# Turning the last unit's head sums on TensorE, joining in pieces of four products, inverting the other sums one by one

### What does this kernel compute?

```python
# attention with a bias by distance: B, T, D = 4, 1024, 128; 16 heads of 8
att = einsum('bhqd,bhkd->bhqk', q, k) / sqrt(8) + bias
o = einsum('bhqk,bhkd->bhqd', softmax(att, -1), v)
x = x + ga * (o.transpose(0, 2, 1, 3).reshape(b, t, d) @ Wo.T)
...
# attention of the causal block (batch and rows as the kernel's inputs give them)
scores = where(causal, einsum('bhqd,bhkd->bhqk', q, k), neg)
ctx = einsum('bhqk,bhkd->bhqd', softmax(scores, -1), v)
hidden = resid + (ctx.transpose(0, 2, 1, 3).reshape(b, s, d) @ o_w + o_b)
```

### What was edited?

Six things, in both attentions unless one is named.

1. The last unit's sums no longer go through DRAM. PE transposes them out of `osb` (`turn`, four transposes for each half), DVE inverts the 16 columns of weight sums and multiplies (`scale_turned`), PE turns the result back with four products against the identity (`back`), into rows 96 to 127, and DVE copies it into `num` (`keep_back`). The two stores of the last unit are gone. Batch 3's other 96 rows (three units) still go through DRAM, but a unit earlier: SP loads their sums at step 492 (304 in the causal case).
2. A join is made in two pieces of four products, in one of four banks; every piece has its own add and its own statistics (`late_turn`, `add_rows`, `measure_rows`). Nine late turns are put at steps of the last unit (`LATE_AT`), three follow it.
3. The reciprocal of 384 columns is replaced by single ones of 128. In the causal case they stand in front of items 379, 385 and 392 of the list of maxima (steps 273, 278 and 283). In the biased case all four follow the last maximum.
4. So in the biased case the whole of writing the inverses back and spreading them (batches 0 to 2 too) moves behind the last maximum; SP does it after the fourth reciprocal.
5. In the causal case the spread inverses have a place of their own (`a.low`), and SP spreads three at step 290.
6. The output bias is added by POOL at the beginning of the causal attention, instead of by DVE in its last unit.

Of the diff, the core:

```diff
+    LAST = (NU - 1) * NQ_
+    FETCH_STEP = (NU - 3) * NQ_ + (LAG + 2) * NPAIR
+    LAST_FETCH = max(last_step + 1, LAST + LAG * NPAIR)
+    if causal:
+        INVERT_AT = {min(x for s in range(FETCH_STEP + 5 + 5 * b, len(STEPS)) for x in STEPS[s]): b for b in range(B - 1)}
+        OUT_STEP, SPREAD_STEP = FETCH_STEP + 20, FETCH_STEP + 22
+        LATE_AT = {LAST + 1: ("join", 0, 0), LAST + 3: ("join", 0, 1), LAST + 5: ("join", 1, 0), LAST + 7: ("join", 1, 1),
+                   LAST + 9: ("join", 2, 0), LAST + 11: ("join", 2, 1), LAST + 13: ("turn", 3, 0), LAST + 16: ("back", 3, 0),
+                   LAST + 19: ("join", 3, 0)}
+    else:
+        INVERT_AT = {}
+        LATE_AT = {LAST + 17: ("join", 0, 0), LAST + 19: ("join", 0, 1), LAST + 21: ("join", 1, 0), LAST + 23: ("turn", 3, 0),
+                   LAST + 25: ("join", 1, 1), LAST + 26: ("back", 3, 0), LAST + 28: ("join", 2, 0), LAST + 30: ("join", 2, 1),
+                   LAST + 31: ("join", 3, 0)}
+    LATE_TURNS = [LATE_AT[s] for s in sorted(LATE_AT)] + [("turn", 3, 1), ("back", 3, 1), ("join", 3, 1)]
...
+    KEPT = (NG - 1) * HG * HD
...
+                    if s == LAST_FETCH:
+                        for half in range(2):
+                            sp.wait_ge(stored[half], (NU - 1) * HG * 16)
+                        sums_in(B - 1)
+                        if causal:
+                            num_load(B - 1)
...
+                sp.wait_ge(inverted, B)
+                for b in range(B - 1 if causal else 0, B):
+                    sums_out(b)
+                sp.wait_ge(few_out, B * 16)
+                if not causal:
+                    sp.wait_ge(pv_done, (NU - 1) * NP_)
+                    for b in range(B - 1):
+                        spread(b)
+                    sp.wait_ge(num_ready, 1)
+                    num_load(B - 1)
+                    sp.wait_ge(num_ready, 2)
                 spread(B - 1)
...
+                def late_turn(kind, b, half):
+                    y = place[kind, b, half]
+                    if y == 0:
+                        pe.wait_ge(a_read, len(ITEMS))
+                    elif y >= 4:
+                        pe.wait_ge(late_read, y - 3)
+                    if kind == "turn":
+                        pe.wait_ge(o_copied, 2 * (NU - 1) + half + 1)
+                    elif kind == "back":
+                        pe.wait_ge(late_read, place["turn", b, half] + 1)
+                    else:
+                        pe.wait_ge(num_ready, b + 1)
+                        if b == B - 1:
+                            pe.wait_ge(late_read, place["back", b, half] + 1)
+                        pe.wait_ge(*((wo_in, 16) if causal else (wo_ready, 1)))
+                    for t in range(HB):
...
+                def scale_turned(half):
+                    bank = filled(place["turn", B - 1, half]).rearrange("p (n d) -> p n d", d=32)
+                    nc.vector.reciprocal(inv[:], bank[:, :, HD]).then_inc(inv_ready, 1)
+                    dve.wait_ge(inv_ready, half + 1)
+                    nc.vector.tensor_tensor(turned[:], bank[:, :, 0:HD], inv[:].unsqueeze(2).broadcast_to([P, HB * HG, HD]),
+                                            ALU.mult).then_inc(late_read, 1)
+                def keep_back(half):
+                    y = place["back", B - 1, half]
+                    filled(y)
+                    nc.vector.tensor_copy(num[KEPT:P, B - 1, half * CH:(half + 1) * CH], k.ps[KEPT:P, A_BANK + y % 4, :]).then_inc(late_read, 1)
                 dve.wait_ge(wo_in, 16)
+                if causal:
+                    weigh_sums(0)
+                    weigh_sums(1)
+                    weigh_sums(2)
+                    add_rows(0, 0)
+                    add_rows(0, 1)
+                    add_rows(1, 0)
+                    invert(3)
+                    add_rows(1, 1)
...
+                else:
+                    for b in range(B):
+                        invert(b)
                     nc.vector.tensor_tensor(wo, wo, k.row[:, 1, :, :], ALU.mult).then_inc(wo_ready, 1)
+                    weigh_sums(0)
...
+                add_rows(3, 0)
+                scale_turned(1)
+                measure_rows(3, 0)
+                keep_back(1)
+                add_rows(3, 1)
+                measure_rows(3, 1)
```

More of the change, by code:

```diff
@@ L1224, in flip @@
                                      near_flat[:, f * CH:(f + 1) * CH], start=True, stop=True).then_inc(flipped, 1)
[L1226 to L1232, removed]
[L1233 to L1235 removed]
+                def late_turn(kind, b, half):
[14 more added lines that the diff above has]
+                    for t in range(HB):
+                        q = half * HB + t
+                        out = k.ps[:, A_BANK + y % 4, t * P:(t + 1) * P]
+                        if kind == "turn":
+                            ins = nc.tensor.transpose(out, osb[:, q * P:(q + 1) * P], k.cst[:, C_ID:C_ID + P])
+                        elif kind == "back":
+                            ins = nc.tensor.matmul(k.ps[KEPT:P, A_BANK + y % 4, t * P:(t + 1) * P],
+                                                   turned[:, t * HG:(t + 1) * HG, :].rearrange("p j d -> p (j d)"),
+                                                   k.cst[:, C_ID:C_ID + P], start=True, stop=True)
+                        else:
+                            ins = nc.tensor.matmul(out, num[:, b, q * P:(q + 1) * P], wo[:, b, :], start=True, stop=True)
+                    ins.then_inc(late_filled, 1)
                 for x in range(BEFORE_FIRST):
@@ L1258, in _, with invert @@
                             value_turn(NU - 1, n, part)
-                join_turn(B - 1)
+                for turn in LATE_TURNS[len(LATE_AT):]:
+                    late_turn(*turn)
             @block.vector
             def _(dve):
+                def invert(b):
+                    rows = few[0:KEPT if b == B - 1 else P, b, :]
+                    dve.wait_ge(few_in[b], 16)
+                    nc.vector.reciprocal(rows, rows).then_inc(inverted, 1)
                 first.vector(dve)
@@ new lines, in filled, with add_rows @@
+                def filled(y):
+                    dve.wait_ge(late_filled, y + 1)
+                    return k.ps[:, A_BANK + y % 4, :]
+                def add_rows(b, half):
+                    y = place["join", b, half]
+                    bank = filled(y)
+                    if causal:
+                        dve.wait_ge(ob_added, B)
+                    rows = a.dst[:, b * TB + half * HB:b * TB + (half + 1) * HB, :]
+                    nc.vector.tensor_tensor(rows, rows, bank.rearrange("p (t d) -> p t d", d=D), ALU.add).then_inc(late_read, 1)
@@ new lines, in measure_rows @@
+                def measure_rows(b, half):
+                    dve.wait_ge(late_read, place["join", b, half] + 1)
+                    measure(nc, k, a.dst, range(b * TB + half * HB, b * TB + (half + 1) * HB))
+                def scale_turned(half):
[4 more added lines that the diff above has]
+                                            ALU.mult).then_inc(late_read, 1)
@@ L1404, in _ @@
                 values(0)
+                if causal:
+                    for b in range(B):
+                        rows = a.dst[:, b * TB:(b + 1) * TB, :]
+                        nc.gpsimd.tensor_tensor(rows, rows, a.ob[:].broadcast_to([P, TB, D]), ALU.add).then_inc(ob_added, 1)
                 if FLIPS:
```

138 lines of the change are left out of this document (68 added, 70 removed).

### What does the profiler show before the change?

One profiled execution on the slowest core, in us unless ns is written; L12 is line 12 of the kernel. 1 busy time (PEld: TensorE's weight loads), 2 busy tenths in 40 slices (PEclk: granted clock), 3 DMA queues, 4 the chain that ended last, 5 costly groups with the idle time before them and its releaser, 6 DMA issues. The chain is left out here.

```text
span 2048.9 us, 41993 instructions
## 1 busy us (share of the span) xinstructions
PE 1670.4 (82%) x15555; PEld 802.4 (39%) x15556; DVE 1533.4 (75%) x2698; ACT 1175.9 (57%) x2162; POOL 836.3 (41%) x1060
## 2 busy tenths in 40 slices
PE   5799999997899999999999817799999986401991
PEld 2666666664233333332332314333333332401771
DVE  5768788876899999999999566788888884540224
ACT  2322222225699898998988724587777774300332
POOL 1100000005488878878777714121212111074454
PEclk8789999998999999999999957799999998555996
DMA  2186000004101001011121015111111131112445
GB/s 81 63 136 92 0 0 0 0 0 138 38 21 37 20 22 36 21 22 28 30 60 31 16 30 160 30 39 38 38 38 33 33 85 39 44 48 58 133 131 144
DMA packets 96026, 103.06 MB, mean 50 GB/s; under 512 B 28289, under 2 KB 62801, under 8 KB 95345
## 3 DMA queue, kind: packets, MB, share of 16 engines
q1 hardware_dynamic: 91760, 92.33, 19.1%
q0 software_dynamic: 4096, 8.43, 1.2%
HBM read 63.65 MB, written 36.80 MB: 49 GB/s over the span
## 5 line engine op out<-in xcount | busy, mean ns | idle before, releaser
L1279 DVE TENSOR_REDUCE ba_at_top<-ps 128x2 f32<-128x1024 f32 x512 | 588.9, 1218 | 19.8 <-PE ps L1166 17.7
L1353 ACT ACTIVATE ba_at_ring<-ps 128x512 f32<-128x512 f32 x1024 | 556.8, 597 | 66.4 <-PE ps L1192 53.1
L1399 POOL TENSOR_TENSOR ba_at_ring<-ba_at_ring,rb_near 128x256 f32<-128x256 f32 (+2 forms) x640 | 485.1, 786 | 149.1 <-ACT ba_at_ring L1353 142.7
L1279 DVE TENSOR_REDUCE ca_at_top<-ps 128x2 f32<-128x1024 f32 (+3 forms) x384 | 348.6, 954 | 73.1 <-PE ps L1176 35.0
L1353 ACT ACTIVATE ca_at_ring<-ps 128x512 f32<-128x512 f32 (+1 forms) x640 | 318.7, 553 | 110.0 <-PE ps L1192 108.1
L1192 PE MATMUL ps<-qop,kop 49*128 49x512 bf16 (+3 forms) x1792 | 321.1, 367 | 34.2 <-DMA qop<-ca_at_negm 8.5
L1211 PE MATMUL ps<-ba_at_ring,ba_at_low 128*32 128x256 f32 (+1 forms) x4864 | 328.0, 356 | 12.1 <-ACT ba_at_osb L1340 9.9
L1166 PE MATMUL ps<-kop,qop 48*128 48x512 bf16 (+3 forms) x1792 | 314.5, 366 | 26.3 <-DVE ca_at_top L1279 10.6
L1389 POOL TENSOR_SCALAR_AFFINE_SELECT ca_at_ring<-ca_at_ring 128x512 f32<-128x512 f32 x128 | 81.1, 646 | 372.3 <-ACT ca_at_ring L1353 372.2
L520 ACT ACTIVATE gm_sg<-ps,gm_bias 128x512 f32<-128x512 f32 x128 | 87.9, 687 | 235.5 <-PE ps L460 235.5
L1192 PEld LDWEIGHTS ps<-qop,kop 49*128 49x128 bf16 x1792 | 81.5, 93 | 350.5 <-ACT ba_at_ring L1353 186.3
(11 more groups left out here) (310 smaller groups left out, 1723.7 us busy)
## 6 DMA issues: line engine op xcount, KB each, us to landing
cs_fc<-in_fc_w SPq DMA_DIRECT2D x32, 256.0 KB
qk_parts<-ba_at_ring SPq DMA_DIRECT2D x24, 256.0 KB, 3.7
qop<-qk_parts SPq DMA_DIRECT2D x64, 96.0 KB
kop<-qk_parts SPq DMA_DIRECT2D x64, 96.0 KB
qk_parts<-ca_at_ring SPq DMA_DIRECT2D x24, 256.0 KB, 3.8
hT<-head_sums SPq DMA_DIRECT2D x10, 512.0 KB, 4.9
ex_xi<-expert_rows_in SPq DMA_DIRECT2D x16, 258.0 KB, 3.0
expert_rows_in<-gm_zero SPq DMA_DIRECT2D x1, 4096.0 KB
```

What stands on the lines that cost most here:

```text
L1279: nc.vector.tensor_reduce(top[:, k0 // CH, half, :, pair, i % HB], k.ps[:, slot:slot + 2, 0:k1 - k0], AX.X, ALU.max).then_inc(a_read, 1)
L1353: nc.scalar.activation(ring[:, ring_of(u, n) * HG + t % HG, 0:width(n)], k.ps[:, B_BANK + bank_of(u, t), 0:width(n)], ACT.Exp).then_inc(ex ...
L1399: ins = nc.gpsimd.tensor_tensor(w, w, a.near[:, u % NG * HG + j, lo - (i - 1) * P:hi - (i - 1) * P], ALU.mult)
```

### How long did it take before?

| | us |
|---|---|
| median of 3 runs | 2051.49 (2051.22 to 2051.5) |
| the profiled execution, its device time | 2050.58 |
| its span, first to last instruction | 2048.9 |
| around the span | 1.7 |

### Faster or slower?

The edit saved 1.0% of the run time.

The changed kernel takes 2029.64 us (median; 2024.89 to 2032.02) against 2051.35 for the kernel before beside it: a ratio of 0.9895, interval 0.9874 to 0.9916. The forecast was 2032.0, and 2031.0 for a profiled execution; the profiled one took 2029.17, span 2026.1.

A forecast was written before the change was run, and what follows sets the result against it. The exposed stretch behind each attention, where dependent transfers leave engines idle, was taken as the bound. Causal -15.6 and biased -4.0 gave -19.6 from 2050.58: 2031.0 profiled, 2032 median (2025 to 2039; eight in ten 2021 to 2043).

The forecast's parts named there:

- Tails: Behind each attention's last copy: an on-chip chain of 6.7 us replaces round trips, gaining 14.6 us causal and 14.0 biased.
- Biased last unit: Biased attention's last unit: writes and spreads move ahead of the first join, PE stands 10.2 us; net +11.7 (9 to 16).
- hidden: Rival, biased last unit: SP's chain is done when PE reaches step 497, so no 10.2 us wait; 2021 us, chance 0.12.
- Biased inversions: Biased reciprocals moved behind the last maximum, no longer between maxima: -1.7 us (1.0 to 2.5).
- Causal inversions: Causal reciprocals split into single ones, removing PE's wait and slow clock behind the block: -4.0 us (1 to 5.2).
- I give back 0.6 for each of those two: Causal inversions: the first two single reciprocals delay maxima, costing 0.6 us each of the gain.
- Causal last unit: Causal attention's last unit: nine late turns replace three joins, with an early first-join wait; +3.0 us (1.5 to 6).
- some 2 us of slow steps more: Causal last unit: PE's waits around the first turn bring a low clock, costing some 2 us as the upper half.
- clock stays low longer: Rival, both last units: PE's slow clock persists after the first joins' waits, spreads at 7.6 us; 2042 us, chance 0.18.
- What is free: POOL's bias adds, 11.3 us, fit in a 16.90 us wait; DVE's adds, fewer stores, semaphores and small tiles cost nothing visible.
- The sum: Both attentions together: causal -15.6 and biased -4.0 give -19.6 us, 2031.0 for the profiled execution, 2032 for the median.
- slower: Rival, biased last unit: transfers at loaded prices make PE's wait at step 497 pass 29.8 us; 2052 or more, chance 0.04.

The follow-up runs named there:

- e1: Changed kernel with the biased attention's join pieces moved later, the first from step 17 to step 24 of the last unit: 2018.2 us, ratio 0.9843 to the kernel before.
- e3: Changed kernel with the biased sums of batches 0 to 2 inverted early, one at a time, then written and spread: 2023.03 us, ratio 0.9877 to the kernel before.
- e5: Changed kernel with the causal inversions of batches 0 to 2 back in one block before the last unit's first maximum: 2033.46 us, ratio 0.9935 to the kernel before.
- e2: Changed kernel with the causal first join piece at step 5 of the last unit in place of step 1: 2024.08 us, ratio 0.9883 to the kernel before.
- e6: Changed kernel with early single inversions in the biased attention and the causal first join piece at step 5: 2016.43 us, ratio 0.984 to the kernel before.
- e10: Changed kernel with the biased attention's three 512 KB loads issued 14 steps later, behind a small write: 2028.55 us, ratio 0.9889 to the kernel before.
- e4: Changed kernel with batch 3's sums again through DRAM after the last copy, in both attentions: 2049.02 us, ratio 0.9997 to the kernel before.
- e8: Changed kernel with whole joins in place of pieces for batches 0 to 2, causal attention only: 2027.65 us, ratio 0.9892 to the kernel before.

### Why was the prediction right, point by point?

**Tails.** Forecast 6.7 us from the end of the copy to the last statistic (5.6 at full clock to 7.8); measured 1191.98 + 0.87 - 1186.53 = 6.3 in both attentions. PE ran at full clock, so the work was the lower sum, 5.6 (0.63 + 0.26 + 0.29 + 1.03 + 0.70 + 1.13 + 0.69 + 0.87); the hand-overs were 0.7 rather than 0.3. The borrowed price of 0.6 for a reciprocal and a product that no row showed was 0.55. The gains, 14.6 and 14.0, were 15.0 and 14.35.

**Biased last unit.** Forecast +11.7, measured +12.0, and the chain agrees link by link. Taken back by the 1.87 us by which the unit started earlier: fourth inversion done 1150.7 (forecast 1150.3), last write issued 1152.8 (1152.2), spread may go 1154.75 (1154.9), it has landed 1159.4 (1159.7), product 1160.6 (1160.9). The stand was 9.98 (10.2). The rival "hidden" failed because PE really arrives 10 us early; e1 and e3 then removed the stand by placing work, without shortening a transfer. The spread took 4.66 us from issue to use, close to the 4.78 of the earlier trace rows. The Trainium skill (DMA: Bandwidth & Descriptors, "Anatomy of one DMA — SWDGE (gpsimd) path") states a fixed 2.0 us and 436 KB per us for another queue; the estimate of 3.2 us worked out from that does not fit this one, and the measurement decides.

**Biased inversions.** Forecast -1.7; the half unit behind the negation of (14,0) went from 21.53 to 19.26, -2.3, and e3 priced three early ones at 1.64. The same half unit takes 19.0 to 19.6 in the eight traces without an inversion in units 13 and 14, so the gain is 1.9 to 2.5.

**Causal inversions.** Forecast -4.0 (1 to 5.2), measured -5.6 and, undone in e5, +5.9; that lies outside the 1 to 5.2. The mechanism was right, the wait and then the clock: the stretch is 57.4 and 57.7 us in the two kernels with one block, 51.7 to 52.4 in the ten without. Mis-sized was the step "I give back 0.6 for each of those two": half unit (14,0), which holds both, took 17.79 us, where those of the units before took 17.62, so 0.17 came back for the two.

**Causal last unit.** Forecast +3.0 (1.5 to 6), measured +6.03: the term that was farthest off. The wait of 1.5 us was right (1.55); the step that failed is "some 2 us of slow steps more", which took the slow stretch to be short. It ran through three pieces, 3 x 0.9 us, and the scores and values between them. This is the rival "clock stays low longer", in one attention only. e2 gave 3.4 us back. That the clock falls there is nothing new, since it falls in the kernel before too. At the same length of low clock, 10.2 us, e6 is 1.75 us shorter than e3 and e10, about the wait of 1.55 that the later join avoids. What sets the length is open: the low stretch ended 12.7 to 14.3 us after the negation in the five traces with the changed kernel's causal joins and 7.5 to 9.8 in the four with later ones, which points to the early join, but 4.7 us after it in e4, which has the early join and the same code up to that point.

**What is free.** GpSimd's bias adds took 9.24 us (four of 2.31; I had borrowed 2.83 from the earlier trace rows) and GpSimd still waited 6.67 where it had waited 16.90. The wait for GpSimd of 1.67 in the earlier trace rows is gone, where 1.0 of it had been booked.

**The sum.** -19.6 was forecast and -19.6 measured in the six stretches, partly by luck: the causal last unit was 3.0 too cheap, against 1.6 in the causal inversions, 0.7 in the tails, 0.6 in the biased inversions and 0.5 in half unit (13,1), for which nothing was forecast and which varies by itself. The execution's time fell by 21.4 us in all; the 1.8 beyond the forecast are the 3.1 of the other stretches, less 1.3 more around the span (3.0 us, where it was 1.7), and nothing in the prediction speaks of either. The rival "slower" asked for a stand of 29.8 us; nothing came near it.

### What carries over to other kernels?

When a round trip is taken out of a tail, see where the transfers of its neighbours land: here 18 of 37.6 us went into two last units, and edits that only place work got 14 of those 18 back. A join that comes up ten microseconds before its operand belongs behind ten microseconds of other steps, even if that bunches the joins. A wait of TensorE costs more than itself when the granted clock falls behind it: in e5 a wait of 2.48 us came with a next half unit 3.9 us longer. So inversions and first joins are best put where TensorE has other work.

### What did the runs show that I had not expected?

A 1 KB write issued behind 1.5 MB of loads on the same queue lands late by a different amount in each profile. TensorE's wait for it was 0.26, 0.35, 0.93, 1.45, 1.84, 1.87 and 1.96 us in seven profiles, and the half unit 19.88, 19.99, 20.56, 21.08, 22.98, 24.12 and 24.42: up to 1.45 us the half unit is longer than e10's 19.78 by no more than the wait, and behind the three longest ones the granted clock fell, as in this stretch of e8 (columns as in the earlier trace rows):

```profile
1066.00:1070.00 4.00, 3.26 (x26) 0.87 (x28) 2.47 (x3) 2.17 (x4) 2.55 (x6) 0.73 0.01 2
1070.00:1074.00 4.00, 4.00 (x34) 1.06 (x32) 2.50 (x3) 2.20 (x5) 0.12 (x1) 0.50 0.00 0
```

Both the kernel before and the changed one carry this; part of the spread between runs of one kernel may come from it, but that is not shown: the four runs of e10, which does not have it, spread as widely (2023.27 to 2031.09) as those of the changed kernel (2024.89 to 2032.02).
